# Taking out GpSimd's addition and drain ahead of each gather and scatter of a mixture-of-experts stage (one Trainium2 core)

## The chip, the core and the metric

The kernel runs as one program on one core of a Trainium2 chip. The metric is the device time of one execution in microseconds (us); lower is better. Engines are named as the profile names them: PE is TensorE's matmul, PEld its weight load, DVE VectorE, ACT ScalarE, POOL GpSimd and SP SyncE. A name with a small q (POOLq) is the queue of that engine: drains, waits and branches.

## The reference, cut to what matters

One block of a transformer on 4096 tokens of 256 features: an attention part with its own layer norm, then this feed-forward part, in which each of 8 experts takes the 512 tokens that score highest for it.

```python
logits = xf @ router_w + router_b
scores = jax.nn.softmax(logits, axis=-1)
G, idx = jax.lax.top_k(scores.T, K)            # K = 512 tokens for each of E = 8 experts
toks = xf[idx]
h1 = jax.nn.relu(jnp.einsum('ekh,ehf->ekf', toks, w1) + b1[:, None, :])
eo = jnp.einsum('ekf,efh->ekh', h1, w2) + b2[:, None, :]
contrib = (eo * G[..., None]).reshape(-1, h)
y = jnp.zeros_like(xf).at[idx.reshape(-1)].add(contrib)
...
x = x + gb * y
```

## The kernel before, in words

The attention part, up to 668 us of the span, is not touched. It leaves the normalised tokens with their scores in a table in DRAM (`h_table`, rows of 264 floats) and the residual in the output tensor (`out_dram`). The feed-forward part is written engine by engine, each with its own order of work and semaphores between them:

- A search for the 512th score of each expert, on DVE, ACT and PE (to about 704 us), turns into a slot number for each token. For expert e, DVE's `one_hots(e)` (lines 2223 to 2232) writes two one-hot tensors, PE's `ids_of(e)` (L2097) multiplies them, and DVE's `take_ids(e)` (L2238 to L2242) makes the list `ids` of 512 row numbers and raises `s_idx`.
- POOL's `gather(e)` waits for `s_idx` and starts four indirect DMAs (L2059), each fetching 128 rows of `h_table` into `tok`. They raise `s_g0[k]`, one for each of the four, for expert 0, and `s_g[e]` for the others.
- PE turns the rows (`turn_first` L2105 for expert 0, `turn` L2114 for the others), DVE copies them out of PSUM (`take_first` L2264, `take_turned` L2269), PE runs `layer1` (L2125), ACT the bias and ReLU (L2205), PE `layer2` (L2135).
- DVE's `contribute(e)` adds the bias (L2278) and writes the weighted result of each 128 tokens into `ctr` (L2280), raising `s_ctr` once for each of the four.
- POOL's `scatter(e)` starts four indirect DMAs (L2076) that add 128 rows each onto `out_dram`. From expert 1 on it waits first until all scatters of earlier experts have landed (`s_sc`).

PE's order is `ids_of(0)`, `ids_of(1)`, `turn_first`, `ids_of(2)`, `layer1(0)`, `ids_of(3)`, and then for each expert `turn(e + 1)`, `layer2(e)`, `ids_of(e + 4)`, `layer1(e + 1)`. DVE's order around the first gather is `take_ids(0)`, `one_hots(1)`, `take_ids(1)`, `one_hots(2)`, `take_first`, `take_ids(2)`. POOL's order is gathers 0 to 3, and then `scatter(e)`, `gather(e + 4)`. SP loads the weights of experts 4 to 7 when `layer2` of an earlier one has ended.

In the kernel before, POOL's wait is followed by an addition on a column of 128 ones (`stand_p`) and a drain of POOL, and only then by the indirect DMAs. In the last expert the third and the fourth scatter share one wait, for all 32 of `s_ctr`.

Of the kernel before, what the change touches and what calls it, by code (L numbers as in the profile page):

```python
# [5 lines left out]
ALU = mybir.AluOpType  # L6
# [7 lines left out]
P = 128  # L14
# [9 lines left out]
E, DFF, CAP = 8, 1024, 512  # L24
FO = DFF // P
CC = CAP // P
# [8 lines left out]
def build_kernel(nc, x, wq, wk, wv, wo, router_w, router_b, w1, b1, w2, b2, c, wmod, out):  # L35
    with ExitStack() as ctx:
        def sb(name, shape, dt=F32):
            return ctx.enter_context(nc.sbuf_tensor(name, shape, dt))

        def sem(name):  # L40
            return ctx.enter_context(nc.semaphore(name))
# [6 lines left out]


        stand = sb("stand", [P, 1])  # L50
        stand_p = sb("stand_p", [P, 1])
        ident = sb("ident", [P, P])
        ones_f = sb("ones_f", [P, P])
        first_of = sb("first_of", [P, HD], BF16)
# [234 lines left out]
        with nc.Block() as blk:  # L289
# [1541 lines left out]
            def _(dve):  # L1831
# [197 lines left out]
            s_tT, s_tt, s_L1, s_h1, s_L2, s_L2free, s_ctr = (sem(n) for n in (  # L2029
                "s_tT", "s_tt", "s_L1", "s_h1", "s_L2", "s_L2free", "s_ctr"))  # L2030
# [21 lines left out]
            @blk.gpsimd  # L2052
            def _(pool):
                def gather(e):
                    pool.wait_ge(s_idx, e + 1)
                    pool.tensor_tensor(stand_p[:, :], ones_f[:, 0:1], ones_f[:, 0:1], ALU.add)
                    pool.drain()
                    for k in range(CC):
                        pool.indirect_dma_start(tok[:, e, k, :], None, h_table,  # L2059
                                                bass.IndirectOffsetOnAxis(ids[:, e, k:k + 1], 0)).then_inc(s_g[e] if e else s_g0[k], 16)  # L2060

                def scatter(e):
                    if e:

                        pool.wait_ge(s_sc, 16 * CC * e)
                    for k in range(CC):
                        if e < E - 1 or k < CC - 2:
                            pool.wait_ge(s_ctr, CC * e + k + 1)
                            pool.tensor_tensor(stand_p[:, :], ones_f[:, 0:1], ones_f[:, 0:1], ALU.add)
                            pool.drain()  # L2070
                        elif k == CC - 2:

                            pool.wait_ge(s_ctr, CC * E)
                            pool.tensor_tensor(stand_p[:, :], ones_f[:, 0:1], ones_f[:, 0:1], ALU.add)
                            pool.drain()
                        pool.indirect_dma_start(out_rows, bass.IndirectOffsetOnAxis(ids[:, e, k:k + 1], 0),  # L2076
                                                ctr[:, e % 2, k, :], None, compute_op=ALU.add).then_inc(s_sc, 16)


                pool.wait_ge(f_out, 16 * LAST)  # L2080
                pool.wait_ge(f_outl[0], 16)
                pool.wait_ge(f_outl[1], 16)
                pool.wait_ge(f_hout, 16 * (B + 1))
                for e in range(4):
                    gather(e)
                for e in range(E):
                    scatter(e)
                    if e + 4 < E:
                        gather(e + 4)
                pool.wait_ge(s_sc, 16 * CC * E)  # L2090
# [326 lines left out]
```

## Time and profile before

| | us |
|---|---|
| median of 3 runs | 964.91 |
| lowest and highest of them | 964.34, 966.69 |
| the profiled execution's own time | 966.9 |
| its span on the core | 965.2 |

The profiled execution took 966.9 us, of which 965.2 us are the span from the first instruction of the program to the last. In a span PE is busy for 832.2 us, DVE 647.3, ACT 470.1 and POOL 316.5. Times in the rows below are counted from the start of the span. TensorE's granted clock is given as a share of its full 2.4 GHz, so 0.50 is 1.2 GHz.

### The profile page before, as it was taken

What the parts mean: (1) busy time and instruction counts of PE and PEld (TensorE: products, weight loads), DVE (VectorE), ACT (ScalarE), POOL (GpSimd) and SP (SyncE); (2) the same over time, 40 slices, a digit from 0 to 9 for tenths busy, and PEclk for the clock granted to TensorE, in tenths of its full rate; (3) what the DMA queues carried; (4) which work ended last, traced back from release to release, by engine and by line L of the source; (5) the groups of instructions that cost most, each with busy time, mean ns of one, the idle gap of its engine ahead of it and who ended that gap; (6) DMA issues with size and microseconds to landing.
All of it is one profiled execution on the core that took longest, in us unless ns stands there. A gap on an engine that the chain in (4) does not pass through costs nothing.

```text
span 965.2 us, 16351 instructions
## 1 busy us (share of the span) xinstructions
PE 832.2 (86%) x6051; PEld 452.6 (47%) x6051; DVE 647.3 (67%) x1449; ACT 470.1 (49%) x633; POOL 316.5 (33%) x511
## 2 busy tenths in 40 slices
PE   6787999989999989999988989883039999999996
PEld 5433444335444444534434534342026667766665
DVE  7877768768697777597884788446876546444441
ACT  2564666764766766567676477642502211122210
POOL 3642333531423512334422212220034333433222
PEclk9988999999999999999999999996559999999998
DMA  4000000000200011200002100203912444331111
GB/s 153 23 1 23 1 22 2 2 2 1 66 23 1 1 51 40 67 1 1 1 1 90 45 1 2 89 24 127 356 32 59 109 127 126 65 102 22 22 22 23
DMA packets 34850, 46.50 MB, mean 48 GB/s; under 512 B 2184, under 2 KB 30928, under 8 KB 34640
## 3 DMA queue, kind: packets, MB, share of 16 engines
q1 hardware_dynamic: 28624, 36.89, 11.4%
q0 software_dynamic: 6144, 8.52, 5.3%
q8 instruction: 51, 0.84, 0.3%
q14 instruction: 31, 0.25, 0.1%
HBM read 32.69 MB, written 12.72 MB: 47 GB/s over the span
## 4 chain that ended last, share of the span: by engine, by line
PE 58%; DVE 18%; ACT 9%; issue 5%; DVEq 5%; POOL 2%; DMA 1%; POOLq 1%; PEld 0%; PEldq 0%; ACTq 0%; SPq 0%
PE ps L2125 12%; PE ps L427 11%; PE ps L2135 11%; ACT p_buf L971 7%; PE ps L457 7%; PE ps L370 6%; DVE p_buf L1331 2%; PE ps L533 2%; PE ps L397 2%; DVE left L1274 2%; DVE junk L2302 1%; DVE kd L1295 1%; PE ps L501 1%; POOLq L811 1%; PE ps L358 1%
## 5 line engine op out<-in xcount | busy, mean ns | idle before, releaser
L971 ACT ACTIVATE p_buf<-ps 128x1024 f32<-128x1024 f32 x288 | 279.5, 1024 | 150.3 <-PE ps L427 133.3
L799 POOL TENSOR_SCALAR_AFFINE_SELECT p_buf<-p_buf 128x512 f32<-128x512 f32 x128 | 97.0, 782 | 304.4 <-ACT p_buf L971 215.9
L457 PE MATMUL ps<-p_buf,vv 128*17 128x512 f32 (+3 forms) x1664 | 152.4, 467 | 3.9 <-DVE p_buf L1331 3.9
L427 PE MATMUL ps<-qx,kd 32*128 32x512 f32 (+3 forms) x1280 | 133.5, 509 | 15.6 <-ACT p_buf L971 12.4
L2205 ACT ACTIVATE h_t<-ps,b_t 128x512 f32<-128x512 f32 x64 | 44.0, 687 | 201.3 <-PE ps L2125 201.3
L2135 PE MATMUL ps<-w_sb,h_t 128*128 128x256 f32 x512 | 112.5, 380 | 0.8 <-ACT h_t L2205 0.8
L2125 PE MATMUL ps<-tok_t,w_sb 128*128 128x512 f32 x256 | 112.7, 599 | 0.0
L2135 PEld LDWEIGHTS ps<-w_sb,h_t 128*128 128x128 f32 x512 | 96.6, 190 | 15.3 <-ACT h_t L2205 1.6
L1331 DVE SCALAR_TENSOR_TENSOR p_buf<-ps,p_buf 128x1024 f32<-128x1024 f32 x64 | 78.2, 1222 | 37.4 <-ACT p_buf L971 19.6
L427 PEld LDWEIGHTS ps<-qx,kd 32*128 32x128 f32 x1280 | 56.5, 187 | 81.6 <-issue 78.2
L370 PE MATMUL ps<-w_t,h_t 128*128 128x512 f32 (+1 forms) x224 | 78.5, 495 | 6.2 <-ACT p_buf L971 3.3
L2076 POOL DMA_INDIRECT out_dram<-ctr,ids x32 | 50.7, 1584 | 89.6 <-issue 89.6
L2125 PEld LDWEIGHTS ps<-tok_t,w_sb 128*128 128x128 f32 x256 | 48.7, 192 | 58.3 <-issue 58.0
L809 POOL TENSOR_TENSOR qk<-y_val,y_one 128x512 f32<-128x512 f32 x32 | 37.5, 1172 | 101.8 <-DVE y_one L1255 100.9
L457 PEld LDWEIGHTS ps<-p_buf,vv 128*17 128x17 f32 x1664 | 34.1, 96 | 66.2 <-issue 57.1
L2278 DVE TENSOR_TENSOR eo<-ps,b_sb 128x256 f32<-128x256 f32 x32 | 13.6, 425 | 72.3 <-PE ps L2135 71.7
L370 PEld LDWEIGHTS ps<-w_t,h_t 128*128 128x128 f32 x224 | 40.5, 190 | 38.7 <-issue 27.6
L953 ACT ACTIVATE y_abs<-ps 128x768 f32<-128x768 f32 x32 | 26.0, 812 | 46.0 <-PE ps L370 46.0
L2258 DVE SCALAR_TENSOR_TENSOR gbk<-gb_sb,of_b,gbk 128x256 f32<-128x256 f32 x96 | 40.1, 480 | 1.8
L1251 DVE TENSOR_REDUCE y_mx<-y_abs 128x48 f32<-128x768 f32 x32 | 30.4, 951 | 15.8 <-ACT y_abs L953 14.9
L2059 POOL DMA_INDIRECT tok<-h_table,ids x32 | 32.0, 1001 | 25.7 <-issue 24.8
L1274 DVE TENSOR_TENSOR_SCAN left<-k_not,minus 128x1024 bf16<-128x1024 bf16 x15 | 37.1, 2472 | 1.1
(320 smaller groups left out, 1245.7 us busy)
## 6 DMA issues: line engine op xcount, KB each, us to landing
w_sb<-in_L_ffn_w_dram SPq DMA_DIRECT2D x16, 1024.0 KB, 8.8
h_table<-xr SPq DMA_DIRECT2D x3, 1056.0 KB, 4.6
x_in<-in_L_attn_x_dram SPq DMA_DIRECT2D x6, 512.0 KB, 3.9
out_dram<-xr SPq DMA_DIRECT2D x3, 1024.0 KB, 5.2
xr<-in_L_attn_x_dram SPq DMA_DIRECT2D x3, 1024.0 KB, 5.7
h_table<-xr SPq DMA_DIRECT2D x2, 528.0 KB, 3.4
xr<-in_L_attn_x_dram SPq DMA_DIRECT2D x2, 512.0 KB, 5.2
p_buf<-in_L_wmod_dram SPq DMA_DIRECT2D x1, 1024.0 KB, 8.6
```

The source lines that it names most:

```text
L370: m = pe.matmul(buf(u)[:, bank, 0:n], src[:, k, (t % 4) * P:(t % 4 + 1) * P], w_t[:, k, lo:lo + n], start=k == 0, stop=k == KD - 1)
L427: m = pe.matmul(o, key, qx[r, par, t0:t0 + w], start=True, stop=not run)
L457: m = pe.matmul(ps[32 * h:32 * h + HD + 1, 6, o:o + w], vv[:, (gi // NG) % 2, i, HG * (gi % NG) + h, :], p_of(gi, u)[:, h, lo:lo + w], sta ...
L799: m = pool.affine_select(p, p, [[0, HG], [1, P]], ALU.is_ge, 0.0, base=0, channel_multiplier=-1)
L971: act.activation(p_of(gi, u)[:, 2 * a:2 * a + 2, :], buf(w), ACT.Exp, scale=0.25).then_inc(free_of(w)[0], 1)
L1274: dve.tensor_tensor_scan(left[:, :], k_not[:, :], minus1[:, :].to_broadcast([P, T]), TOPK + 0.5, ALU.add, ALU.add)
L1331: dve.scalar_tensor_tensor(pb, buf(u), 1.0, pb, ALU.is_gt, ALU.mult).then_inc(free_of(u)[0], 1)
L2076: pool.indirect_dma_start(out_rows, bass.IndirectOffsetOnAxis(ids[:, e, k:k + 1], 0), ctr[:, e % 2, k, :], None, compute_op=ALU.add).then_ ...
L2125: m = pe.matmul(ps[:, L1_BANKS[f % 3], :], w1_sb[:, e % WB, k, f * P:(f + 1) * P], tok_t[:, e % 2, k, :], start=k == 0, stop=k == KD - 1)
L2135: m = pe.matmul(ps[:, 4 + q % 2, 0:D], h1_t[:, f, q * P:(q + 1) * P], w2_sb[:, e % WB, f, :], start=f == 0, stop=f == FO - 1)
L2205: act.activation(h1_t[:, f, :], ps[:, L1_BANKS[f % 3], :], ACT.Relu, bias=b1_t[:, e * FO + f:e * FO + f + 1]).then_inc(s_h1, 1)
L2258: dve.scalar_tensor_tensor(gbk[:, a, q, :], gb_sb[:, b, :], of_b[:, e, q, b:b + 1], gbk[:, a, q, :], ALU.mult, ALU.add)
```

## The change

Each of the 39 additions with its drain (8 ahead of gathers, 31 ahead of scatters) is taken out, so that each wait stands directly ahead of an indirect DMA. The last expert's special case goes too: its third scatter now waits for its own quarter and its fourth for its own.

```diff
@@ gather(e) and scatter(e) on GpSimd
                 def gather(e):
                     pool.wait_ge(s_idx, e + 1)
-                    pool.tensor_tensor(stand_p[:, :], ones_f[:, 0:1], ones_f[:, 0:1], ALU.add)
-                    pool.drain()
                     for k in range(CC):
                         pool.indirect_dma_start(tok[:, e, k, :], None, h_table,
                                                 bass.IndirectOffsetOnAxis(ids[:, e, k:k + 1], 0)).then_inc(s_g[e] if e else s_g0[k], 16)
@@
                     for k in range(CC):
-                        if e < E - 1 or k < CC - 2:
-                            pool.wait_ge(s_ctr, CC * e + k + 1)
-                            pool.tensor_tensor(stand_p[:, :], ones_f[:, 0:1], ones_f[:, 0:1], ALU.add)
-                            pool.drain()
-                        elif k == CC - 2:
-
-                            pool.wait_ge(s_ctr, CC * E)
-                            pool.tensor_tensor(stand_p[:, :], ones_f[:, 0:1], ones_f[:, 0:1], ALU.add)
-                            pool.drain()
+                        pool.wait_ge(s_ctr, CC * e + k + 1)
                         pool.indirect_dma_start(out_rows, bass.IndirectOffsetOnAxis(ids[:, e, k:k + 1], 0),
                                                 ctr[:, e % 2, k, :], None, compute_op=ALU.add).then_inc(s_sc, 16)
```

No other engine's instructions change their order. On POOL, at the first two gathers, this stands in the kernel before (drains are not listed by this view; the names in brackets are the semaphores that an instruction waits for):

```order
L2056 TENSOR_TENSOR stand_p<-ones_f 128x1 [waits f_hout,f_outl1,s_idx,f_outl0,f_out]
L2059 DMA tok<-h_table,ids 128x264 x4
L2056 TENSOR_TENSOR stand_p<-ones_f 128x1 [waits s_idx]
L2059 DMA tok<-h_table,ids 128x264 x4
L2056 TENSOR_TENSOR stand_p<-ones_f 128x1 [waits s_idx]
```

and this in the changed kernel, where the gather's line is L2056:

```order
L2056 DMA tok<-h_table,ids 128x264 [waits f_hout,f_outl1,s_idx,f_outl0,f_out]
L2056 DMA tok<-h_table,ids 128x264 x3
L2056 DMA tok<-h_table,ids 128x264 [waits s_idx]
L2056 DMA tok<-h_table,ids 128x264 x3
L2056 DMA tok<-h_table,ids 128x264 [waits s_idx]
```

The first DMA of each gather now carries the wait, and nothing stands between the fourth DMA of one gather and the first of the next but that wait.

On POOL, at the end of the program, the last expert's four scatters stand so before:

```order
L2069 TENSOR_TENSOR stand_p<-ones_f 128x1 [waits s_ctr,s_sc]
L2076 DMA out_dram<-ctr,ids 4096x256
L2069 TENSOR_TENSOR stand_p<-ones_f 128x1 [waits s_ctr]
L2076 DMA out_dram<-ctr,ids 4096x256
L2074 TENSOR_TENSOR stand_p<-ones_f 128x1 [waits s_ctr]
L2076 DMA out_dram<-ctr,ids 4096x256 x2
L289 UNCONDITIONAL_BRANCH [waits s_sc]
```

and so in the changed kernel, where the scatter's line is L2065 (the rows begin with the last scatters of expert 6):

```order
L2065 DMA out_dram<-ctr,ids 4096x256 [waits s_ctr] x3
L2065 DMA out_dram<-ctr,ids 4096x256 [waits s_ctr,s_sc]
L2065 DMA out_dram<-ctr,ids 4096x256 [waits s_ctr] x3
L288 UNCONDITIONAL_BRANCH [waits s_sc]
```

Each of the four now waits by itself, and the two last ones no longer go as a pair.

## Rows read from the trace of the kernel before

**Rows 1.** The page: the span, and each engine's busy time.
```profile
span 965.2 us, 16351 instructions
...
PE 832.2 (86%) x6051; PEld 452.6 (47%) x6051; DVE 647.3 (67%) x1449; ACT 470.1 (49%) x633; POOL 316.5 (33%) x511
```

**Rows 2.** Busy time by stretch (stretch, length; busy us of each engine; granted clock).
```profile
767.00:942.00 175.00, 174.85 (x721) 116.62 (x718) 80.66 (x195) 33.11 (x49) 61.44 (x69) 1.00 0.31 68
```

**Rows 3.** The chain that ended last, around the first gather (start, us, what).
```profile
711.18 0.04 POOLq L2055
...
711.29 0.69 POOLq L2057
711.98 0.97 issue
712.95 1.24 POOL tok L2059
...
717.02 2.78 DMA tok<-h_table,ids
...
719.85 0.69 PE ps L2105 x2
720.54 0.97 PE ps L2097 x32
721.50 14.96 PE ps L2125 x32
...
753.09 13.93 PE ps L2125 x32
```

**Rows 4.** DVE's timeline ahead of layer 1 of expert 0.
```profile
713.91 0.37 DVE L2231 TENSOR_SCALAR oh_hi<-oh_hi,p_col 128x512 bf16<-128x512 bf16 x1
...
719.12 0.35 DVE L2231 TENSOR_SCALAR oh_hi<-oh_hi,p_col 128x512 bf16<-128x512 bf16 x1
719.59 0.69 DVE L2264 COPY tok_t<-ps 128x512 f32<-128x512 f32 x1
720.57 0.69 DVE L2264 COPY tok_t<-ps 128x512 f32<-128x512 f32 x1 [0.29 <-PE ps L2105]
```

**Rows 5.** Busy time by stretch, one us each, where the granted clock changes.
```profile
722.00:723.00 1.00, 1.00 (x2) 0.34 (x1) 0.75 (x4) 0.00 (x0) 0.95 (x1) 0.50 0.48 131
723.00:724.00 1.00, 1.00 (x3) 0.46 (x2) 1.00 (x2) 0.00 (x0) 0.73 (x1) 0.73 0.39 101
```

**Rows 6.** The timeline of DVE and POOL at the last expert's scatters.
```profile
948.66 1.56 POOL L2076 DMA_INDIRECT out_dram<-ctr,ids  x1 [0.84 <-issue]
...
950.38 0.48 DVE L2280 SCALAR_TENSOR_TENSOR ctr<-eo,tok,gbk 128x256 f32<-128x256 f32 x1
...
953.26 1.56 POOL L2076 DMA_INDIRECT out_dram<-ctr,ids  x1 [2.12 <-issue]
...
953.84 0.48 DVE L2280 SCALAR_TENSOR_TENSOR ctr<-eo,tok,gbk 128x256 f32<-128x256 f32 x1
...
957.29 0.48 DVE L2280 SCALAR_TENSOR_TENSOR ctr<-eo,tok,gbk 128x256 f32<-128x256 f32 x1
957.87 0.18 POOL L2074 TENSOR_TENSOR stand_p<-ones_f 128x1 f32<-128x1 f32 x1 [3.04 <-DVE ctr L2280]
958.89 1.56 POOL L2076 DMA_INDIRECT out_dram<-ctr,ids  x1 [0.84 <-issue]
960.75 1.57 POOL L2076 DMA_INDIRECT out_dram<-ctr,ids  x1 [0.30 <-issue]
```

**Rows 7.** POOL's drains by line: duration in ns (min/median/max), first and last start.
```profile
L2070 POOLq DRAIN  x30: 345/4019/8567, 744.0 to 950.9; - x30
...
L2070 POOLq DRAIN  x1: 1639/1639/1639, 950.9 to 950.9; - x1
...
L2075 POOLq DRAIN  x1: 360/360/360, 957.8 to 957.8; - x1
```

**Rows 8.** The 32 scatters: from issue to landing.
```profile
DMA to landing us min/median/max: 3.6/3.8/8.3
```

More of the change, by code:

```diff
@@ L50, in build_kernel @@
         stand = sb("stand", [P, 1])
-        stand_p = sb("stand_p", [P, 1])
         ident = sb("ident", [P, P])
```

## The prediction, made before the changed kernel ran

> **What bounds the kernel now.** I read the page first: PE is busy for 86% of the span and POOL for 33% [rows 1], so a change on POOL can only matter where PE, or the end of the program, waits for it. The busy time by stretch says where that is not: from 767 to 942 us PE is busy for 174.85 of 175 us [rows 2], so nothing that POOL does there reaches the end. The chain that ended last says where it is. It goes through POOL at two places only: around the first gather, where it runs from the release of POOL through its drain, its four DMAs and the landing of the last into PE [rows 3], and in the last expert's scatters, after PE has finished. The timeline of these scatters [rows 6] and the durations of the drains [rows 7] say what POOL does there.
>
> The drains are the thing to look at. A drain with no DMA under way takes 0.35 to 0.36 us; the median one takes 4.02 us and the longest 8.57 [rows 7]. The scatters take 3.8 us from issue to landing in the median and 8.3 at most [rows 8]. One case in full: the scatter issued at 948.66 lands at about 948.66 + 3.8 = 952.46; the next drain begins at 950.9 and takes 1.64 us, to about 952.55; the next scatter starts at 953.26, 0.71 us later [rows 6, 7]. So a drain holds POOL until the indirect DMAs already issued have landed. The addition itself (0.18 us) is small.
>
> **The cost of the edit, part by part.**
>
> *The 28 scatter drains of experts 0 to 6, and the gathers' from expert 1 on: nothing.* They cost POOL about 4 us each, but the gathers run three experts ahead and PE does not wait [rows 2]. SP's weight loads hang on PE and do not move. If PE's cover were not there, each drain of 4 us would count.
>
> *The end of the program.* The last quarter of `ctr` is ready at 957.29 + 0.48 = 957.77, POOL's drain starts at 957.8 and its addition at 957.87. Two scatters are then issued one behind the other, at 958.89 and at 960.75 [rows 6, 7]; the one at 960.75 lands at about 964.55, and the span ends at 965.2. With the change the second quarter's scatter need not wait for the first to land: its data is there at 950.38 + 0.48 = 950.86, and it is issued then and not at 953.26. The third is issued soon after 953.84 + 0.48 = 954.32, is through at the latest by 957, and the fourth alone stands behind the last `ctr`. When does it start after a release at 957.82? No row shows an indirect DMA that carries a wait. The nearest rows bound it. A DMA that stands directly behind another starts 0.30 us after it ("issue" ahead of 960.75 [rows 6]); that is what remains when it is already queued: start 958.12, gain 960.75 - 958.12 = 2.63. A DMA behind a drain starts 0.71 us after it (957.8 + 0.36 to 958.89 [rows 6, 7]), since it can be prepared only once the drain has ended: start 958.53, gain 2.22. And if the drain were not what costs the time at all, it starts at 958.89 as its pair does now: gain 1.86. I take 2.6 us, by the row of 0.30: a DMA that waits for its own semaphore stands at the head of the queue for 3 us before it is released, as the second of a pair does.
>
> The Trainium skill (Perfetto Trace Analysis, DMA Instruction — SWDGE (GPSIMD)) says that such an instruction is decoded and put into a wait queue before its semaphores are looked at. By that rule the preparation lies ahead of the release, and the gain is the 2.63; without it, the 2.22. The trace of before has no waiting DMA that would show it.
>
> *The first gather.* POOL is released at 711.18 + 0.04 = 711.22; the first DMA starts at 712.95 [rows 3]. With the two prices above it starts at 711.22 + 0.07 + 0.30 = 711.6 or 0.4 later (0.07 is the gap from 711.22 to the drain's start at 711.29 [rows 3]), so all four land 0.95 to 1.35 us sooner; the last at about 718.5 and not 719.80. But the next work is not released by this alone. DVE is behind: it finishes `one_hots(2)` at 719.12 + 0.35 = 719.47 and copies the first half of the turned tokens at 719.59 [rows 4], neither of which waits for the gather's end. Today the second copy waits 0.29 us for PE and starts at 720.57 [rows 4]. After the change it can start when the first copy ends, 719.59 + 0.69 = 720.28, 0.29 us sooner. PE's `ids_of(2)` can begin when `one_hots(2)` is ready, near 719.6 and not at 720.54, and is no longer last. So layer 1 of expert 0 starts 0.29 us before its 721.50 [rows 3]. The other 1.0 us of the gather is hidden by DVE.
>
> What 0.29 us are worth depends on the clock. In the microsecond 722 to 723 PE has the lower level, 0.50 (1.2 GHz), and at about 723.5 it is granted 2.4 GHz (the mean over 723 to 724 is 0.73 [rows 5]), after some 3 us of unbroken PE work. The first layer 1 takes 14.96 us against 13.93 for the next [rows 3]: 1.03 us are lost to the low level. If the clock rises at the same moment, 0.29 us more of work at half speed are worth 0.15; if it rises as much earlier as PE starts, 0.29; if it follows the gathers, whose turns on PE move by 1.35 us, up to 0.29/2 + 1.35/2 = 0.8. I take 0.25.
>
> *Sum.* 2.6 + 0.25 = 2.85 us. The profiled execution takes 966.9, so it would take 964.05. The median of the runs is 2.0 below the profiled one; the same saving gives 964.91 - 2.85 = 962.06, so **962.1 us**. That is 0.295%, just at the 0.3% (2.9 us) that a measurement of this kernel can tell from no change.
>
> **The rivals.**
>
> *The DMA's own preparation is not hidden behind its wait.* For it: behind a drain it always takes 0.71 us. Against: 0.30 behind another DMA. The end gains 1.86 to 2.22; with 0.25 at the first gather the time is 962.4 to 962.8.
>
> *The waiting DMA takes the landing wait over from the drain.* If the hardware or its queue lets an indirect DMA with a wait start only when the one before has landed, the change makes the end worse, since the last two lose their pairing: the second starts at 952.46 + 0.71 = 953.17, the third at 953.17 + 3.8 + 0.71 = 957.68, the fourth at 957.68 + 3.8 + 0.71 = 962.19 where it now starts at 960.75. That is 1.44 slower, less 0.25 at the first gather: 966.1. For it: every scatter that had to wait for data also started only after a landing. Against: it is the drain's own record that lasts 1.64 us, and a DMA without a drain starts 0.30 behind its neighbour [rows 6, 7]. It decides for slower from the point where the fourth scatter starts after 960.75 + 0.25 = 961.0.
>
> *GpSimd and DVE get in each other's way.* The second gather's DMAs, today held by a drain until after `one_hots(2)`, will be prepared beside DVE's last work ahead of `take_first`. If the one blocks the other for a DMA's preparation (1.24 us is the longest in rows 3), the second copy ends 1.24 - 0.29 = 0.95 later than now, and at half clock costs about 0.5: the sum is 2.1, the time 962.8. Against: DVE's TENSOR_SCALAR took 0.37 us at 713.91, in the middle of the DMA of 712.95 to 714.19, and 0.35 at 719.12 with no DMA beside it [rows 3, 4].
>
> The Trainium skill (SBUF — State Buffer, Who interferes with whom) speaks for this rival: a VectorE operation that uses the port pair shared with GpSimd and a descriptor being written exclude each other for the whole instruction. By it the sum would be that 2.1. The pair 0.37 and 0.35 does not bear it out.
>
> *The clock rises earlier.* PE's first turns move forward by up to 1.35 us; if the rise comes a whole stretch sooner and covers all of the first layer 1, it gives back the 1.03 us: 2.6 + 0.15 + 1.03 = 3.8, or 961.1.
>
> **How the numbers follow.** Forecast 0.48 (own range 961.6 to 962.8 with the spread of the runs), preparation not hidden 0.24, landing wait taken over 0.08, GpSimd against DVE 0.06, clock earlier 0.14. The range 960.8 to 964.4 takes in all but the landing wait and the tails of the runs, which spread over 2.35 us. The forecast lies on the bound, so half of it, the earlier clock and a little of the others make faster by over 0.3%: 0.43. Within 0.3%: 0.52, the other half, the 0.24 and the landing wait, whose 1.2 us are 0.12%. Slower by over 0.3%: 0.05, by something not listed.
>
> **What would show it.** In the changed profile: no gap of 2 us between scatters; the last expert's four scatters each 0.3 to 0.4 us behind their `ctr`, the last at 958.1 to 958.2 if PE ends as now; its landing 3.8 us later, and the end some 0.65 behind that. At the first gather: the first DMA 0.4 us behind `take_ids(0)`; DVE's second copy with no idle time before it; layer 1 some 0.3 us sooner; PE full from there. The prediction is wrong if the last scatter starts more than 0.8 us behind its data, if the scatters still stand a landing apart, if landings grow because several are in flight, or if DVE's operations beside gathers grow.

## The result

The changed kernel is a little slower: 968.2 us in the median of 20 runs (966.27 to 970.46) against 966.62 for the kernel before in 20 runs of its own (964.22 to 968.08). The ratio is 1.0025, with a 95% interval from 1.0017 to 1.0034, so some 2.4 us more. (The medians alone are 1.6 us apart; the means, 968.44 and 966.10, are 2.3 apart.) The forecast was 2.85 us less, in a range from 960.8 to 964.4. (The three runs shown before the prediction had a median of 964.91; as a ratio the forecast is 0.997.) The prediction was wrong.

### The profile page after: what moved, and what is told of

It reads as the page before. It is cut to its first block, busy times and chain, and to the rows that moved or that the text cites. A ratio compares the mean times of both kernels' runs of the same rounds, so it can differ in the third digit from the quotient of the medians.

```text
span 968.6 us, 16273 instructions
## 1 busy us (share of the span) xinstructions
PE 831.5 (86%) x6051; PEld 452.1 (47%) x6051; DVE 648.3 (67%) x1449; ACT 470.1 (49%) x633; POOL 308.2 (32%) x472
## 4 chain that ended last, share of the span: by engine, by line
PE 59%; DVE 18%; ACT 9%; DVEq 5%; issue 4%; POOL 1%; DMA 1%; POOLq 1%; PEld 0%; PEldq 0%; ACTq 0%; SPq 0%
PE ps L2124 12%; PE ps L2114 12%; PE ps L426 11%; PE ps L456 7%; ACT p_buf L970 7%; PE ps L369 6%; DVE p_buf L1330 2%; PE ps L532 2%; DVE left L1273 2%; PE ps L396 2%; DVE junk L2291 1%; DVE kd L1294 1%; PE ps L500 1%; POOLq L810 1%; DVEq L1290 1%
## 5 line engine op out<-in xcount | busy, mean ns | idle before, releaser
L2065 POOL DMA_INDIRECT out_dram<-ctr,ids x32 | 50.3, 1572 | 145.0 <-DVE ctr L2269 145.0
L2056 POOL DMA_INDIRECT tok<-h_table,ids x32 | 32.5, 1015 | 72.5 <-DVEq L2231 63.4
```

## The profile after

The profiled execution of the changed kernel took 970.46 us with a span of 968.6. Its list of rows for expert 0 was ready 1.1 us later than in the profiled execution before, behind code that is the same, so stretches are compared, and not times from the start. From that list to the end of the span it is 256.3 us after and 254.1 before, 2.2 us more.

The program's end first, which is where the gain was to come from. These are DVE's last two results and POOL's last two scatters in the timeline of the changed kernel; they answer to [rows 6].

```profile
954.88 0.48 DVE L2269 SCALAR_TENSOR_TENSOR ctr<-eo,tok,gbk 128x256 f32<-128x256 f32 x1
955.64 1.56 POOL L2065 DMA_INDIRECT out_dram<-ctr,ids  x1 [1.90 <-DVE ctr L2269]
957.79 0.42 DVE L2267 TENSOR_TENSOR eo<-ps,b_sb 128x256 f32<-128x256 f32 x1 [2.42 <-PE ps L2124]
958.33 0.48 DVE L2269 SCALAR_TENSOR_TENSOR ctr<-eo,tok,gbk 128x256 f32<-128x256 f32 x1
959.10 1.56 POOL L2065 DMA_INDIRECT out_dram<-ctr,ids  x1 [1.90 <-DVE ctr L2269]
```

Each scatter starts 0.3 us behind its data: 955.64 against 954.88 + 0.48, and 959.10 against 958.33 + 0.48 = 958.81. Before, the last started 960.75 - 957.77 = 2.98 us behind its data. So 2.69 us are won there. They do not reach the end. The queue's own instructions behind the last line of the kernel show why; here are the branch that waits for the last landing and the drain behind it, first before the change and then after it (POOL's queue at the program's end: count, duration in ns, start).

```profile
L289 POOLq COMPARE_BRANCH  x1: 50/50/50, 964.6 to 964.6; - x1
L289 POOLq DRAIN  x1: 205/205/205, 964.8 to 964.8; - x1
```

```profile
L288 POOLq COMPARE_BRANCH  x1: 41/41/41, 962.9 to 962.9; - x1
L288 POOLq DRAIN  x1: 5292/5292/5292, 963.0 to 963.0; - x1
```

The program ends with a drain of every engine, which the kernel's text does not show. Before the change it took POOL 0.205 us; now it takes 5.292. The last scatter had landed at 962.9, 3.8 us after its issue as before. The sum over the end is -2.69 (the scatter behind its data) and 5.292 - 0.205 = +5.09: 2.4 us slower, which is what the runs show.

The first gather in the chain that ended last, to be read against [rows 3]:

```profile
712.33 0.04 POOLq L2054
712.37 0.92 issue
713.29 2.01 POOL tok L2056
...
718.12 2.82 DMA tok<-h_table,ids
720.94 0.04 issue
720.98 0.69 PE ps L2094 x2
721.67 0.97 PE ps L2086 x32
722.64 14.86 PE ps L2114 x32
```

The wait for the list of rows is an instruction of its own (712.33). The first DMA starts 0.92 us behind it and takes 2.01 us, to 715.30; before, it ended at 712.95 + 1.24 = 714.19. From the release that is 2.93 us now and 2.97 then: nothing is gained. Layer 1 starts 722.64 - 712.37 = 10.27 us behind the release, before 721.50 - 711.22 = 10.28. (The order view of the changed kernel, shown before the prediction, put all five waits on the first DMA. The trace has the last of them ahead of it, as an instruction of its own.)

What the first DMA ran beside is DVE's second one-hot operation, which reads two inputs from SBUF. Here it is after the change and then before it (DVE's timeline):

```profile
712.99 1.22 DVE L2214 TENSOR_TENSOR oh_lo<-slot_f,iota_lo 128x1024 bf16<-128x1024 bf16 x1
```

```profile
711.85 1.22 DVE L2225 TENSOR_TENSOR oh_lo<-slot_f,iota_lo 128x1024 bf16<-128x1024 bf16 x1
```

It ends at 714.21 after and at 713.07 before, and the DMA ends 1.09 and 1.12 us behind that. The experiment with a quiet DVE comes back to this.

The landing of the scatters did not change, and the longest drains of the middle are gone without any effect on PE, as forecast. This is the group of the 32 scatters after (from issue to landing), against [rows 8], and the busy time of the middle stretch (first PE's), against [rows 2]:

```profile
DMA to landing us min/median/max: 3.6/3.8/7.5
```

```profile
769.00:943.00 174.00, 173.89 (x712) 115.80 (x712) 80.84 (x195) 32.38 (x48) 49.55 (x36) 1.00 0.29 64
```

## The experiments

Theory A: a drain of POOL costs a time for each DMA that POOL has issued since its last drain; the 39 drains had paid it in POOL's idle time, and without them the program's last one pays for all 64. The main rival, B: the last drain waits a fixed time behind the last scatter, whatever came before.

**One drain put back, in idle time.** The edit against the changed kernel:

```diff
                 def scatter(e):
+                    if e == E - 1:
+                        pool.drain()
                     if e:
```

> The changed kernel with one drain of GpSimd put back, in its idle time ahead of the last expert's scatters, so that 4 indirect DMAs are left undrained at the end. Theory A (the last drain of the program works off every indirect DMA since the drain before it, 64 in 5.29 us, so 0.08 us each): the added drain takes about 5 us, ends long before 948 us, and the program's last drain falls to 0.3 to 0.5 us; the time is 2.4 to 2.9 us below the kernel before. Theory B (the last drain waits a fixed time after the last scatter, which any drain right ahead of it would have taken over): it stays at 5.3 us and the time stays 2.4 us above the kernel before.

Measured: 961.88 us in the median, ratio 0.9963 (0.9948 to 0.9977), faster than the kernel before. The drain that was put in and the program's last:

```profile
L2061 POOLq DRAIN  x1: 6767/6767/6767, 926.3 to 926.3; - x1
```

```profile
L288 POOLq DRAIN  x1: 376/376/376, 959.2 to 959.2; - x1
```

The drain that was put in ends at 933.09, 12 us ahead of the next scatter at 945.35, and hides. Its 6.77 us begin ahead of the last of the 60 DMAs before it, whose issue ends at 928.12; from there it is 4.97 us. The program's last one falls from 5.292 to 0.376 us with 4 DMAs left. B falls. By the ratio the kernel is 3.6 us (2.2 to 5.0) below the kernel before. The terms give 2.69 - 0.17 = 2.5, which the interval holds. The end's gain that the forecast counted on is there, with one drain kept out of 39.

**How the cost grows.** The same drain ahead of expert 4's scatters instead (16 DMAs left):

```diff
                 def scatter(e):
+                    if e == 4:
+                        pool.drain()
                     if e:
```

> The changed kernel with one drain put back ahead of expert 4's scatters, behind the last gather, so that 16 indirect DMAs are left at the end. Theory A, a cost for each undrained DMA: the added drain (48 DMAs) takes about 4 us and the program's last 1.3 to 1.5 us. Theory B, a fixed wait: the last drain stays at 5.3 us. Theory C, only the gathers' DMAs count: the last drain is 0.2 us.

```profile
L288 POOLq DRAIN  x1: 1356/1356/1356, 962.6 to 962.6; - x1
```

1.356 us for 16 (one run, 966.11 us), so theory A holds and C falls too: the 16 are all scatters. The drain that was put in took 11.27 us, where 4 were expected; its record begins before the four gathers ahead of it are issued (at 843.8, the last of them at 848.97), and it ends at 855.1. That is 5.2 us behind the last of these, 1.2 more than 48 DMAs would give; they are issued beside a weight load. Why it is longer stays open.

**The drain beside the landing.**

```diff
+                pool.drain()
                 pool.wait_ge(s_sc, 16 * CC * E)
```

> The changed kernel with one drain between the last scatter's issue and the wait for its landing. Theory A, the drain is work of GpSimd's for each DMA: it can begin behind the last scatter's issue at about 960.7 us and runs beside the 3.8 us of the landing, so it ends near 966.0 and the program's own last drain takes 0.2 us: 2 us below the changed kernel, about the time of the kernel before. Theory B, the drain waits some 5 us from the landing of the last DMA: nothing is gained.

Measured: 965.34 us, ratio 1.0005 (0.9992 to 1.0018), the time of the kernel before. The last scatter is issued from 955.96 to 957.52; the drain that was put in, and behind it the program's own:

```profile
L2079 POOLq DRAIN  x1: 7094/7094/7094, 955.7 to 955.7; - x1
```

```profile
L288 POOLq DRAIN  x1: 47/47/47, 963.1 to 963.1; - x1
```

The 7.094 us end at 962.82, 5.30 us behind the end of the last issue, while the last DMA had landed at 959.82. So the time for 64 DMAs runs from the issue on and beside the landing; it doesn't begin when the last DMA has landed. The 4.97 us for 60 DMAs in the first experiment fit the same count. With none left the program's last drain takes 0.047 us.

**Additions without drains.** The kernel before with its 39 additions on columns of their own (`stand_p` made 40 wide) and no drain; at each of the 39 places:

```diff
-                    pool.tensor_tensor(stand_p[:, :], ones_f[:, 0:1], ones_f[:, 0:1], ALU.add)
-                    pool.drain()
+                    pool.tensor_tensor(stand_p[:, col[0]:col[0] + 1], ones_f[:, 0:1], ones_f[:, 0:1], ALU.add)
+                    col[0] += 1
```

> The kernel before with the 39 additions kept (each on a column of its own) and the 39 drains left out; the waits stay on the additions and the last two scatters share one. Theory A, the drains both held the scatters and kept the last drain short: scatters follow their data without a gap of 2 us, each by 0.7 us or more since no DMA carries a wait, and the program's last drain takes about 5.3 us. Rival: the additions are what does GpSimd's bookkeeping; then the last drain stays at 0.2 us. The first gather's DMA: if it is long (2.0 us) because no drain stands ahead of it, it is 2.0 here too.

One run: 971.36 us, the slowest of all. POOL's timeline in the last expert:

```profile
951.09 0.18 POOL L2071 TENSOR_TENSOR stand_p<-ones_f 128x1 f32<-128x1 f32 x1 [1.12 <-DVE ctr L2282]
951.43 1.57 POOL L2078 DMA_INDIRECT out_dram<-ctr,ids  x1 [0.16 <-issue]
957.99 0.18 POOL L2076 TENSOR_TENSOR stand_p<-ones_f 128x1 f32<-128x1 f32 x1 [5.00 <-DVE ctr L2282]
958.33 1.56 POOL L2078 DMA_INDIRECT out_dram<-ctr,ids  x1 [0.16 <-issue]
960.20 1.57 POOL L2078 DMA_INDIRECT out_dram<-ctr,ids  x1 [0.30 <-issue]
```

```profile
L289 POOLq DRAIN  x1: 5288/5288/5288, 964.1 to 964.1; - x1
```

The additions do nothing for the last drain. They tell something else: behind an addition that waited, the DMA starts 0.16 us later and not the 0.7 that I expected. With the drain beside the addition it was 0.71 us behind the drain, so that time too came with the drain. The pair at the end costs its 1.87 us, with the 5 us drain on top.

**Each half of the change alone.** The scatters changed, the gathers as before (against the changed kernel):

```diff
                 def gather(e):
                     pool.wait_ge(s_idx, e + 1)
+                    pool.tensor_tensor(stand_p[:, :], ones_f[:, 0:1], ones_f[:, 0:1], ALU.add)
+                    pool.drain()
```

> The change in the scatters alone; the 8 gathers keep their addition and drain. Theory A (the program's last drain costs 0.083 us for each indirect DMA since the drain before): the drain ahead of gather 7 is the last one, 4 gathers and 16 scatters follow it, so the last drain takes about 1.7 us; the last scatter starts 0.3 us behind its data; 0.8 to 1.1 us below the kernel before. Theory B (what counts is whether a scatter has a drain): the last drain takes 5.3 us and the time is 2.4 us above the kernel before.

Measured: 964.25 us, ratio 0.9989 (0.9977 to 1.0002), so 1.1 us less, as expected in size, with an interval that just touches no change.

```profile
L289 POOLq DRAIN  x1: 1677/1677/1677, 962.4 to 962.4; - x1
```

The gathers changed, the scatters as before (against the kernel before):

```diff
                 def gather(e):
                     pool.wait_ge(s_idx, e + 1)
-                    pool.tensor_tensor(stand_p[:, :], ones_f[:, 0:1], ones_f[:, 0:1], ALU.add)
-                    pool.drain()
```

> The change in the gathers alone; the scatters keep addition and drain and the last two stay a pair. Theory A (a drain costs 0.083 us for each DMA since the last drain, and the last drain is long only if none came before it): the program's last drain takes 0.2 us, the end is that of the kernel before; the first drain of a scatter, with 16 gathers behind it, is the one that pays. The first gather's DMA starts 0.9 us behind its release and takes 2.0 us as in the changed kernel, and layer 1 starts 10.35 us behind the list of rows as before: no difference to the kernel before. Rival: part of the changed kernel's 2.4 us comes from the gathers; then this kernel is slower by over 0.5 us.

Measured: 966.05 us, ratio 1.0003 (0.9992 to 1.0014): nothing, and the program's last drain is the short one.

```profile
L289 POOLq DRAIN  x1: 205/205/205, 964.6 to 964.6; - x1
```

The count shows in this kernel's own drains too, where no DMA is under way: with one scatter and four gathers since the drain before, a drain takes 0.69 us, and with one scatter alone 0.35. Four DMAs more cost 0.34 us, 0.085 apiece. (Both drains stand beside an addition, which the program's last one does not.)

```profile
L2068 POOLq DRAIN  x1: 689/689/689, 803.1 to 803.1; - x1
```

```profile
L2068 POOLq DRAIN  x1: 350/350/350, 890.2 to 890.2; - x1
```

**What is counted.** The kernel of the second experiment with 16 small plain DMAs more behind its drain:

```diff
+                    if e >= 6:
+                        for i in range(8 * (e - 6), 8 * (e - 5)):
+                            pool.dma_start(tiny[0:1, i:i + 1], b1[0:1, i:i + 1]).then_inc(s_tiny, 16)
...
+                pool.wait_ge(s_tiny, 16 * 16)
                 pool.wait_ge(s_sc, 16 * CC * E)
```

> The kernel of e2 (16 indirect DMAs left at the end, last drain 1.35 us) with 16 plain DMAs of 4 bytes each issued by GpSimd, 8 ahead of expert 6's scatters and 8 ahead of expert 7's. If the last drain costs a time for each DMA whatever it moves, it is 32 x 0.083 = 2.7 us. If it costs by rows or bytes moved, or by indirect DMAs alone, it stays near 1.35 us.

```profile
L289 POOLq DRAIN  x1: 2673/2673/2673, 959.4 to 959.4; - x1
```

2.673 us for 32 DMAs, half of them of 4 bytes (one run, 963.99 us). So it is the number of DMAs, not their rows or bytes, nor that they are indirect. All the last drains together:

```
DMAs since the drain before    0      2      4      16     20     32     64
last drain, us                 0.047  0.205  0.376  1.356  1.677  2.673  5.292
0.047 + 0.082 x DMAs           0.047  0.211  0.375  1.359  1.687  2.671  5.295
```

**The first gather.** It had not moved, and two things were in question: the separate wait, and the long first DMA. To the kernel with one drain ahead of the last scatters an addition was added that takes the four early waits, so that the first DMA has one wait to carry:

```diff
                 pool.wait_ge(f_hout, 16 * (B + 1))
+                pool.tensor_tensor(stand_p[:, :], ones_f[:, 0:1], ones_f[:, 0:1], ALU.add)
                 for e in range(4):
                     gather(e)
```

> The kernel of e1 (one drain ahead of the last scatters), in which an addition ahead of gather 0 takes the four waits for the attention part's stores, so that the first gather's DMA waits for the list of rows alone. Theory A (a DMA that carries its last wait starts 0.3 us behind the release, one behind a separate wait 0.7 to 0.9): it starts 0.3 us behind the release. If what made the first DMA long is its preparation beginning early or late, its end moves 0.6 us forward too and layer 1 of expert 0 starts up to 0.3 us sooner. Rival (something else fixes when the first DMA is through, a cold start or DVE's two-input operations): its record begins sooner and ends 2.9 us behind the release as before, and layer 1 is not sooner.

Measured: 963.28 us, ratio 0.9968 (0.9952 to 0.9985). The chain around it, from DVE's last work to layer 1, and the first two DMAs in POOL's timeline:

```profile
711.13 0.12 issue
711.25 0.69 DVE oh_hi L2216
...
719.58 0.69 DVE tok_t L2257
720.27 0.64 DVEq L2258
720.91 0.14 issue
721.04 4.03 PE ps L2118 x6
```

```profile
711.46 1.59 POOL L2057 DMA_INDIRECT tok<-h_table,ids  x1 [39.07 <-DVEq L2235]
713.36 1.31 POOL L2057 DMA_INDIRECT tok<-h_table,ids  x1 [0.30 <-issue]
```

Now the first DMA starts 0.3 us behind the release (DVE's drain ends at 711.16) and is through at 713.05, 1.9 us behind it and not 2.9. The rival falls in the form that it had. The chain leaves POOL altogether and runs through DVE's one-hots and its copy; layer 1 starts 721.04 - 711.16 = 9.88 us behind the list. Before, its first matmul started at 721.44, 10.29 us behind the list at 711.15 (the 721.50 of [rows 3] is where the chain cuts it):

```profile
721.44 3.00 PE L2125 MATMUL ps<-tok_t,w_sb 128*128 128x512 f32 x4
```

So DVE is the limit that the prediction had named, 0.41 us away and not 0.29, since its two copies overlap a little. Not all of it arrives, since more of layer 1 then runs at TensorE's lower level, 0.50: its first pass takes 15.19 us (721.04 to 736.23) where it took 15.02 (721.44 to 736.46). That leaves 0.24 us in these two profiles.

**A gather ahead of the first.** The same kernel with one indirect DMA of row 0, nearly 40 us ahead:

```diff
+                pool.memset(warm_ids[:, :], 0)
+                pool.drain()
...
+                pool.indirect_dma_start(tok[:, E - 1, 0, :], None, h_table,
+                                        bass.IndirectOffsetOnAxis(warm_ids[:, 0:1], 0)).then_inc(s_warm, 16)
+                pool.wait_ge(s_warm, 16)
                 pool.tensor_tensor(stand_p[:, :], ones_f[:, 0:1], ones_f[:, 0:1], ALU.add)
```

> The kernel of e6 with one more indirect DMA, of row 0 into a place that gather 7 overwrites later, some 40 us ahead of gather 0. Theory C (the first indirect DMA of the program is long because it is the first, a cold start): gather 0's first DMA takes 0.96 us like the others and ends 1.3 us behind its release; the last row lands 1.6 us sooner; layer 1 of expert 0 starts 0.3 us sooner, held by DVE's copy from there on. Theory D (DVE's operations with two SBUF inputs hold it): it stays 2.0 us or more, ending 2.9 us behind the release.

Measured: 962.88 us, ratio 0.9979 (0.9964 to 0.9993).

```profile
709.05 1.35 POOL L2059 DMA_INDIRECT tok<-h_table,ids  x1 [31.08 <-DVEq L2242]
710.70 0.95 POOL L2059 DMA_INDIRECT tok<-h_table,ids  x1 [0.30 <-issue]
```

The two first DMAs take 1.35 and 0.95 us in place of 1.59 and 1.31, not the 0.96 expected for a warm start of the first. Layer 1 starts 718.65 - 708.77 = 9.88 us behind the list, to the hundredth as without it: the rows come earlier and DVE does not.

**A quiet DVE.** To the kernel with the addition, two reductions of 2.35 us together, with one input each, are added between the list and the one-hots:

```diff
                 take_ids(0)
+                for i in range(2):
+                    dve.tensor_reduce(begun[:, i:i + 1], junk[:, :, :].rearrange("p m c -> p (m c)"), AX.X, ALU.max)
                 one_hots(1)
```

> The kernel of e6 with two reductions with a single SBUF input (about 1.1 us each) put on DVE between the list of rows for expert 0 and the one-hots of expert 1, so that no DVE operation with two SBUF inputs runs beside the first indirect DMA. Theory D: that DMA takes 0.96 us and ends 1.3 us behind its release. Theory C, a cold start: it still takes 2.0 us or more. Layer 1 is later by the reductions' 2.2 us, since DVE comes later; that is not what is looked at.

```profile
707.58 1.24 POOL L2057 DMA_INDIRECT tok<-h_table,ids  x1 [39.07 <-DVEq L2235]
709.13 0.96 POOL L2057 DMA_INDIRECT tok<-h_table,ids  x1 [0.30 <-issue]
...
710.23 1.22 DVE L2218 TENSOR_TENSOR oh_lo<-slot_f,iota_lo 128x1024 bf16<-128x1024 bf16 x1
710.39 1.88 POOL L2057 DMA_INDIRECT tok<-h_table,ids  x1 [0.30 <-issue]
```

One run: 962.79 us. The first DMA takes 1.24 us, neither the 0.96 of D nor the 2.0 of C, and it is now the third, beside DVE's operation with two inputs, that takes 1.88. Each theory has a part of it. The extra gather of the experiment before was the first indirect DMA of its program, and where it started no DVE operation with two inputs from SBUF was running:

```profile
670.63 1.24 POOL L2080 DMA_INDIRECT tok<-h_table,warm_ids  x1 [8.69 <-DMA h_table<-xr]
```

It takes 1.24 us as well, 0.29 more than the 0.95 of later ones, and only the first of a program does. The rest is DVE's. The third DMA here ends at 712.27, 0.82 us behind the end of DVE's operation (711.45), and that is the rule in the profiles of all 13 kernels. Of the gathers' indirect DMAs other than a program's first, 36 take over 1.1 us. Each of the 36 started while DVE ran an operation with two inputs from SBUF, and ended 0.81 to 0.89 us behind the end of that operation. The 11 first ones that started in such a place ended 1.09 to 1.13 us behind it, which is the same with the 0.29. Five others started with over 0.2 us of such an operation left, by the records, and were held less or not at all; that stays open. DVE's operations kept their 0.69 and 1.22 us.

This is what took the first gather's gain in the changed kernel. The separate wait put the DMA's start 0.92 us behind the release, inside the one-hot operation of 1.22 us, and it was through only 1.09 us behind its end, as before. With the wait carried by the DMA it started 0.3 us behind the release, inside the shorter operation ahead of that one (711.25 to 711.94), and was through 1.11 us behind the end of this one.

**One drain and the addition, once more.** This is the kernel of the section on the first gather again, with the one drain ahead of the last scatters and the addition that takes the early waits, in six more runs:

> The kernel of e6 again, timed in more rounds (one drain ahead of the last expert's scatters, and an addition that takes the four early waits): by the parts 2.6 us at the end less 0.17 for the last drain, and 0.25 us at the first gather, so 2.7 us (0.28%) below the kernel before; e1 measured 0.37% and e6 0.32%.

Measured: 962.38 us, ratio 0.9963 (0.9949 to 0.9976), so 0.37% or 3.6 us below the kernel before (the parts, 2.69 at the end, 0.17 for the last drain and some 0.2 at the first gather, give 2.7, which its interval, 2.3 to 4.9 us, holds), and with the changed kernel's 1.0025 some 0.6% below that. It beats both. Whether the addition is worth its 0.2 us can't be read from the times: the kernel without it has the same ratio, 0.9963, and only the profile shows the earlier start of layer 1.

## Why the prediction was wrong

**What bounds the kernel** was read rightly: PE hides POOL from 722 us to the last expert, and only the two ends of the feed-forward part count. That drains hold POOL until the DMAs issued have landed was right too: the prediction's one case in full, the scatter issued at 948.66, landed at 952.48 in the trace, and the drain ended at 952.55. It was not all that a drain does.

**The 28 scatter drains of experts 0 to 6, and the gathers' from expert 1 on: "nothing".** This is the step that failed. I asked what each drain cost where it stood and found it hidden. I did not ask what it did there that would be left over. Each worked off the DMAs issued since the last one, at 0.082 us apiece, beside PE's work. Without them the program's own last drain does it for all 64, when nothing runs beside it: 5.09 us more, where the sum had 0. None of the five cases held this one. The rival that was slower had a wait moving from the drains into the scatters; what moved was the work for each DMA, and it moved into the drain at the end.

**The end, 2.6 us.** The start of the last scatter was right, with its mechanism. The last scatter starts 0.29 us behind its data; before it was 2.98, so 2.69 are won. The Trainium skill's rule (Perfetto Trace Analysis, DMA Instruction — SWDGE (GPSIMD)), that such an instruction is decoded and put into a wait queue before its semaphores are looked at, agrees with the trace after: a scatter whose wait it carries itself starts 0.29 us behind the data, and one behind a separate wait (the last expert's first, at 949.29, behind a wait that ended at 948.58) 0.71.

**The first gather, 0.25 us.** This step failed too, at the DMA's own end. The sum let it end 1.24 us behind an earlier start. It started 0.92 us behind the release where it had started 712.95 - 711.22 = 1.73 behind, but it lasted 2.01 us and not 1.24, because DVE's one-hot operation held it: nothing came. That DVE's copy would be the limit beyond was right, and was measured at 0.41 us once the wait was carried by the DMA, of which 0.24 arrived.

**The rivals.** Preparation not hidden: fell, by the 0.29. The landing wait taken over: fell; the last expert's second scatter started at 952.19, before the first had landed (949.29 + 3.8 = 953.1). GpSimd against DVE: it holds the other way round. DVE's operations kept their times, which is all that the prediction's pair of 0.37 and 0.35 us looked at, while GpSimd's first DMA was held 0.8 us longer by them than before. The clock: layer 1's first pass took 14.86 us after and 14.96 before, so it did not move here. But it moves from one execution to another, whatever the change: the first two experiments' kernels have the same instructions up to there, and the pass took 16.00 us in the one profile, where the granted clock stayed at 0.50 until some 4 us into it, and 14.94 in the other, where it rose after 2. A time of 1 us at this place is therefore no sign of the change.

**The sum by measured terms:** -2.69 at the last scatter, 0 at the first gather, +5.09 in the last drain, together +2.4 us; the ratio gives +2.4 (1.6 to 3.3).

## What to carry to other kernels

An instruction that seems idle may be doing work that someone must do: before a drain on GpSimd's queue is taken out, count the DMAs issued since the last one and find where the program drains next, for the price here was 0.08 us for each DMA, at 4 bytes as at 128 rows. Keep one drain in the last idle stretch ahead of the tail, and none between the tail's DMAs. Let a DMA on the tail carry its own last wait, with earlier waits taken by something cheap ahead of it. See which of DVE's operations with two inputs from SBUF runs where such a DMA starts, since it may have to sit it out. And look at the queue's own instructions behind the last line of the kernel, where such a bill arrives.

## What the runs showed of the hardware that was not expected

- GpSimd's last drain takes 0.047 + 0.082 us for each DMA issued since the drain before, from 0 to 64 DMAs to within 0.01 us, the same for indirect ones of 128 rows and plain ones of 4 bytes.
- This work runs beside the landing of the DMAs issued last: for 64 DMAs a drain ended 5.30 us behind the end of the last issue, and for 60 it ended 4.97 behind it. For 48 beside a weight load it was 5.2 where the count gives 4.0. A drain behind a single scatter under way ended 0.07 us behind its landing.
- An indirect DMA starts 0.27 to 0.30 us behind the semaphore that it carries itself, 0.14 to 0.20 (in one place 0.46) behind an addition that waited, and 0.7 to 0.92 behind a separate wait or a drain.
- A gather's indirect DMA that starts while DVE runs an operation with two inputs from SBUF ends 0.81 to 0.89 us behind the end of that operation (36 cases that took 1.1 to 2.0 us against 0.95 alone; five started so and were held less).
- A program's first indirect DMA takes 0.29 us more than the others, 1.24 against 0.95 us.
